# Expert blocks of 128 tokens instead of 256, with down products one block behind up products

## The diff under test

A block has 128 slots (MB = 128), so there are 71 instead of 39. A product of up weights now has 128 columns of tokens. TensorE's order within a turn is up products of block j, transposes of block j+1, down products of block j-1. The transposed rows, the Gelu results' fp16 parts, the PSUM banks of the up products and of the transposes have two buffers. ScalarE and VectorE work on halves of a block's hidden units (four groups of 128 rows at a time) instead of quarters. GpSimd no longer waits at the end of a scatter until it has landed but before the next scatter. A small table of the router moves into space in the weights' buffer.

```diff
@@ -33,8 +33,8 @@
 PT_W = 1280
 WORK = 57 * 1024
 
-MB = 256
-MT = MB // P
+MB = 128
+assert MB == P
 BLOCKS = (2 * N + E * (MB - 1)) // MB
 UNROLL = 2
...
@@ -177,8 +177,8 @@
         sig = carve_r([P, B * NT, E], F32)
         pick = carve_r([P, 2, B * NT, E], F32)
         key = carve_r([P, B * NT, E], F32)
-        behind = carve_2([P, 2 * MT * 2 * C], F16)
-        xg = behind.rearrange("p (u i c) -> p u i c", u=2, i=MT)
+        behind = carve_2([P, 4 * 2 * C], F16)
+        xg = behind[:, 0:2 * 2 * C].rearrange("p (u c) -> p u c", u=2)
         carve_r2 = carver(behind)
         picked = carve_r2([P, B * NT, E], F16)
...
@@ -927,48 +927,51 @@
             nc.vector.tensor_copy(slot_share[:], ps[:, 6, P:P + SLOTS // P]).then_inc(tokens_ready, 1)
             dve.wait_ge(tokens_ready, 3)
 
-            def block_in(j):
+            def block_in(j, u):
                 dve.wait_ge(xgT_done, at(j, 1, 1))
-                nc.vector.tensor_copy(xgT[:].rearrange("p k t -> p (k t)"), half(7)).then_inc(xgT_ready, 1)
-
-            def block_split(j):
-                for q in range(NF // 2):
-                    dve.wait_ge(m_gelu_ready, at(j, NF, 2 * q + 2))
-                    g = m_gelu[:, q % 2]
-                    nc.vector.tensor_copy(m_hi[:, 2 * q:2 * q + 2, :], g).then_inc(m_hi_ready, 1)
-                    dve.wait_ge(m_hi_ready, at(j, NF // 2, q + 1))
-                    nc.vector.tensor_tensor(m_lo[:, 2 * q:2 * q + 2, :], g, m_hi[:, 2 * q:2 * q + 2, :], ALU.subtract).then_inc(m_lo_ready, 1)
-
-            def block_out(j, u, count):
+                nc.vector.tensor_copy(xgT[:, u].rearrange("p k t -> p (k t)"), half(6 + u)[:, 0:2 * KC * MB]).then_inc(xgT_ready, 1)
+
+            def block_split(j, u, q):
+
+                dve.wait_ge(m_gelu_ready, at(j, NF, NF // 2 * (q + 1)))
+                f = slice(q * NF // 2, (q + 1) * NF // 2)
+                nc.vector.tensor_copy(m_hi[:, u, f, :], m_gelu[:, q]).then_inc(m_hi_ready, 1)
+                dve.wait_ge(m_hi_ready, at(j, 2, q + 1))
+                nc.vector.tensor_tensor(m_lo[:, u, f, :], m_gelu[:, q], m_hi[:, u, f, :], ALU.subtract).then_inc(m_lo_ready, 1)
+
+            def block_out(j, u, landed):
                 e = nc.vector.value_load(block_expert[0:1, bass.ds(j, 1)], min_val=0, max_val=E - 1)
-                nc.vector.tensor_copy(g_share[:], slot_share[:, bass.ds(j * MT, MT)]).then_inc(g_share_ready, 1)
+                nc.vector.tensor_copy(g_share[:, u, :], slot_share[:, bass.ds(j, 1)]).then_inc(g_share_ready, 1)
                 dve.wait_ge(m_out_done, at(j, 1, 1))
-                if count is not None:
-                    dve.wait_ge(added, 16 * MT * count)
-                nc.vector.tensor_tensor(m_y[:, u], ps[:, 4 + u, :].rearrange("p (i c) -> p i c", i=MT),
-                                        bdn[:, bass.ds(e, 1), :].to_broadcast([P, MT, C]), ALU.add).then_inc(y_sum_ready, 1)
+                if landed is not None:
+                    dve.wait_ge(added, 16 * landed)
+                nc.vector.tensor_tensor(m_y[:, u], ps[:, 4 + u, 0:C], bdn[:, bass.ds(e, 1), :].rearrange("p o c -> p (o c)"),
+                                        ALU.add).then_inc(y_sum_ready, 1)
                 dve.wait_ge(g_share_ready, at(j, 1, 1))
                 dve.wait_ge(y_sum_ready, at(j, 1, 1))
                 dve.sem_inc(passed, 1)
-                for i in range(MT):
-                    ins = nc.vector.tensor_scalar(m_y[:, u, i, :], m_y[:, u, i, :], g_share[:, i:i + 1], None, ALU.mult)
-                ins.then_inc(y_out_ready, 1)
-
-            block_in(0)
-            block_split(0)
+                nc.vector.tensor_scalar(m_y[:, u, :], m_y[:, u, :], g_share[:, u, 0:1], None, ALU.mult).then_inc(y_out_ready, 1)
+
+            def turn(j, u, first=False, last=False):
+
+                block_split(j, u, 0)
+                if not last:
+                    block_in(j + 1, 1 - u)
+                block_split(j, u, 1)
+                block_out(j - 1, 1 - u, None if first else j - 2)
+
+            block_in(0, 0)
+            block_split(0, 0, 0)
+            block_in(1, 1)
+            block_split(0, 0, 1)
             dve.wait_ge(bdn_loaded, 16)
-
-            def pair(it, first):
+            turn(1, 1, True)
+            turn(2, 0, True)
+            with dve.Fori(1, BLOCKS // 2 - 1) as it:
                 for u in range(2):
-                    j = it * 2 + u + 1
-                    block_in(j)
-
-                    block_out(j - 1, u, None if first else j - 2)
-                    block_split(j)
-
-            pair(0, True)
-            with dve.Fori(1, BLOCKS // 2) as it:
-                pair(it, False)
+                    turn(it * 2 + u + 1, 1 - u)
+            turn(BLOCKS - 2, 1)
+            turn(BLOCKS - 1, 0, last=True)
             block_out(BLOCKS - 1, 0, BLOCKS - 2)
 
         @block.scalar
@@ -1162,22 +1165,22 @@
                     shared(it * 2 + u)
 
 
-            def block_gelu(j):
+            def block_gelu(j, u, first=False):
                 e = nc.scalar.value_load(block_expert[0:1, bass.ds(j, 1)], min_val=0, max_val=E - 1)
                 for f in range(NF):
-                    q = f // 2
-                    if f % 2 == 0:
-                        sc.wait_ge(mh_done, at(j, NF // 2, q + 1))
-                    if q >= 2 and f % 2 == 0:
-                        sc.wait_ge(m_lo_ready, at(j, NF // 2, q - 1))
-                    sc.sem_inc(passed, 1)
-                    nc.scalar.activation(m_gelu[:, q % 2, f % 2, :], ps[:, q, (f % 2) * MB:(f % 2 + 1) * MB], ACT.Gelu,
+                    q, z = f // (NF // 2), f % (NF // 2)
+                    if z == 0 and not first:
+                        sc.wait_ge(m_lo_ready, at(j, 2, q - 1))
+                    if z == 0:
+                        sc.wait_ge(mh_done, at(j, 2, q + 1))
+                        sc.sem_inc(passed, 1)
+                    nc.scalar.activation(m_gelu[:, q, z, :], ps[:, 2 * u + q, z * MB:(z + 1) * MB], ACT.Gelu,
                                          bias=bup[:, bass.ds(e, 1), f:f + 1].rearrange("p o n -> p (o n)")).then_inc(m_gelu_ready, 1)
 
-            block_gelu(0)
+            block_gelu(0, 0, True)
             with sc.Fori(0, BLOCKS // 2) as it:
                 for u in range(2):
-                    block_gelu(it * 2 + u + 1)
+                    block_gelu(it * 2 + u + 1, 1 - u)
 
         @block.gpsimd
         def _(pool):
@@ -1349,36 +1352,37 @@
             pool.wait_ge(tokens_ready, 3)
 
             def gather(j, u):
-                nc.gpsimd.tensor_copy(g_token[:, u, :], tokens_u[:, 0, bass.ds(j * MT, MT)]).then_inc(g_token_ready, 1)
+                nc.gpsimd.tensor_copy(g_token[:, u, :], tokens_u[:, 0, bass.ds(j, 1)]).then_inc(g_token_ready, 1)
                 pool.wait_ge(g_token_ready, at(j, 1, 1))
                 pool.sem_inc(passed, 1)
-                for i in range(MT):
-                    nc.gpsimd.indirect_dma_start(xg[:, u, i, :], None, xh_dram,
-                                                 bass.IndirectOffsetOnAxis(g_token[:, u, i:i + 1], 0)).then_inc(gathered[u], 16)
-
-            def add(j, u):
-
-                nc.gpsimd.tensor_copy(g_dest[:], tokens_u[:, 1, bass.ds(j * MT, MT)]).then_inc(g_dest_ready, 1)
+                nc.gpsimd.indirect_dma_start(xg[:, u, :], None, xh_dram,
+                                             bass.IndirectOffsetOnAxis(g_token[:, u, :], 0)).then_inc(gathered[u], 16)
+
+            def add(j, u, first=False):
+
+                nc.gpsimd.tensor_copy(g_dest[:, u, :], tokens_u[:, 1, bass.ds(j, 1)]).then_inc(g_dest_ready, 1)
                 pool.wait_ge(g_dest_ready, at(j, 1, 1))
                 pool.wait_ge(y_out_ready, at(j, 1, 1))
+                if not first:
+                    pool.wait_ge(added, at(j, 16, 0))
                 pool.sem_inc(passed, 1)
-                for i in range(MT):
-                    nc.gpsimd.indirect_dma_start(res_dram, bass.IndirectOffsetOnAxis(g_dest[:, i:i + 1], 0),
-                                                 m_y[:, u, i, :], None, compute_op=ALU.add).then_inc(added, 16)
-                pool.wait_ge(added, at(j, 16 * MT, 16 * MT))
-                pool.sem_inc(passed, 1)
+                nc.gpsimd.indirect_dma_start(res_dram, bass.IndirectOffsetOnAxis(g_dest[:, u, :], 0),
+                                             m_y[:, u, :], None, compute_op=ALU.add).then_inc(added, 16)
+
+            def turn(j, u, first=False):
+                pool.wait_ge(xgT_done, at(j, 1, 1))
+                gather(j + 2, u)
+                add(j, u, first)
 
             gather(0, 0)
             gather(1, 1)
-            with pool.Fori(0, BLOCKS // 2 - 1) as it:
+            turn(0, 0, True)
+            turn(1, 1)
+            with pool.Fori(1, BLOCKS // 2 - 1) as it:
                 for u in range(2):
-                    j = it * 2 + u
-                    pool.wait_ge(xgT_done, at(j, 1, 1))
-                    gather(j + 2, u)
```

(78 more changed lines are left out.)

## The computation

```python
scores = sigmoid(x_flat @ gate_w.T + gate_bias)          # x_flat: 4096 x 256
top_scores, top_idx = top_k(scores, 2)
top_scores = top_scores / (top_scores.sum(-1, keepdims=True) + 1e-06)
w = zeros((T, E)).at[arange(T)[:, None], top_idx].add(top_scores)
h1 = einsum('th,efh->etf', x_flat, Wu) + bu[:, None, :]
a1 = gelu(h1, approximate=False)
y = einsum('etf,ehf->eth', a1, Wd) + bd[:, None, :]
combined = einsum('te,eth->th', w, y)
shared = (gelu(x_flat @ sWu.T + sbu) @ sWd.T + sbd) * 0.1
return combined + shared
```

## The kernel as it stood

| | us |
|---|---|
| median of 3 runs | 1600.29 |
| the profiled execution: span from first to last instruction | 1590.1 |
| TensorE busy (matmuls) | 1290.6, 81% |
| VectorE busy | 1108.5, 70% |
| ScalarE busy | 701.2, 44% |
| GpSimd busy | 818.9, 51% |
| mean granted TensorE clock | 0.929 |
| first transposes of the expert stage start at | 1124.07 |
| its last down product ends at | 1566.8 |

### Profiler output for the unedited kernel

One profiled execution on the slowest core, in us unless ns is written; L12 is line 12 of the kernel. 1 busy time (PEld: TensorE's weight loads), 2 busy tenths in 40 slices (PEclk: granted clock), 3 DMA queues, 4 the chain that ended last, 5 costly groups with the idle time before them and its releaser, 6 DMA issues.

```text
span 1590.1 us, 34467 instructions
## 1 busy us (share of the span) xinstructions
PE 1290.6 (81%) x10074; PEld 860.3 (54%) x10075; DVE 1108.5 (70%) x2888; ACT 701.2 (44%) x1342; POOL 818.9 (51%) x1274
## 2 busy tenths in 40 slices
PE   3777877878777778777778787788799999999993
PEld 2335335343343353433434454555688888888883
DVE  7878788779787887797874765676365555555562
ACT  4554754555547545555473333242132322323230
POOL 5453654545536545445364347757355554545451
PEclk9799897998999979989988899999899999999997
DMA  3100301103003021030020444552232223232234
GB/s 129 68 1 15 107 0 67 54 0 119 1 13 107 0 67 54 0 119 1 13 94 14 177 120 120 146 132 66 76 47 46 46 46 46 46 46 47 45 49 122
DMA packets 60629, 98.06 MB, mean 62 GB/s; under 512 B 7583, under 2 KB 51053, under 8 KB 58045
## 3 DMA queue, kind: packets, MB, share of 16 engines
q1 hardware_dynamic: 43533, 76.80, 15.0%
q0 software_dynamic: 17024, 20.53, 8.2%
HBM read 70.11 MB, written 31.60 MB: 64 GB/s over the span
## 4 chain that ended last, share of the span: by engine, by line
PE 48%; DVE 22%; issue 12%; ACT 7%; POOL 6%; DMA 2%; DVEq 1%; POOLq 0%; ACTq 0%; SPq 0%
PE ps L1718 13%; PE ps L1704 13%; PE ps L1470 4%; PE ps L1655 3%; PE ps L1515 3%; DVE ps L632 3%; PE ps L1644 2%; PE ps L1458 2%; ACT weights_region L1058 2%; DVE work_region L632 2%; PE ps L1436 2%; PE ps L1407 2%; ACT weights_region L1028 2%; POOL rstd L1192 2%; DVE stats L523 2%
## 5 line engine op out<-in xcount | busy, mean ns | idle before, releaser
L1174 ACT ACTIVATE work_region<-ps,bup 128x256 f32<-128x256 f32 x312 | 131.1, 471 | 327.3 <-PE ps L1704 323.5
L632 DVE CUSTOM_DVE_ANT_0 ps<-ps,work_region 128x512 f32<-128x512 f32 (+3 forms) x512 | 234.4, 526 | 14.1 <-PE ps L1436 13.6
L1718 PE MATMUL ps<-weights_region,work_region 128*128 x1872 | 218.6, 273 | 5.6 <-issue 1.2
L1704 PE MATMUL ps<-work_region,weights_region 128*128 128x256 f16 x1872 | 212.0, 274 | 1.1 <-DVE work_region L932 1.1
L1718 PEld LDWEIGHTS ps<-weights_region,work_region 128*128 128x128 f16 x1872 | 177.0, 98 | 38.4 <-issue 16.8
L1028 ACT ACTIVATE weights_region<-ps 128x512 f32<-128x512 f32 (+1 forms) x256 | 167.4, 700 | 68.1 <-PE ps L1458 63.4
L1704 PEld LDWEIGHTS ps<-work_region,weights_region 128*128 x1872 | 183.8, 98 | 23.1 <-issue 1.4
L1228 POOL TENSOR_SCALAR_AFFINE_SELECT weights_region<-weights_region 128x128 f32<-128x128 f32 x512 | 135.3, 296 | 82.8 <-ACT weights_region L1028 82.4
L1366 POOL DMA_INDIRECT res_dram<-work_region,g_dest x78 | 134.3, 1722 | 80.3 <-DVE work_region L954 62.7
L1436 PE MATMUL ps<-weights_region 128*128 128x512 f16 (+3 forms) x512 | 136.7, 358 | 30.7 <-DVE work_region L632 28.0
L1192 POOL TENSOR_TENSOR rstd<-mv,minus_half 128x1 f32<-128x1 f32 x96 | 61.4, 642 | 144.1 <-DVE mv L526 144.1
(11 more groups left out here) (152 smaller groups left out, 2400.9 us busy)
## 6 DMA issues: line engine op xcount, KB each, us to landing
work_region<-in_x SPq DMA_DIRECT2D x16, 512.0 KB, 5.4
weights_region<-in_ctx SPq DMA_DIRECT2D x8, 1024.0 KB, 5.6
weights_region<-in_ctxT SPq DMA_DIRECT2D x8, 1024.0 KB, 7.7
work_region<-in_wu SPq DMA_DIRECT2D x8, 1024.0 KB, 5.4
work_region<-in_wd SPq DMA_DIRECT2D x8, 1024.0 KB, 7.5
x_dram<-work_region SPq DMA_DIRECT2D x8, 512.0 KB, 2.9
xh_dram<-work_region SPq DMA_DIRECT2D x8, 512.0 KB, 2.9
xt_dram<-work_region SPq DMA_DIRECT2D x8, 512.0 KB, 3.9
```

The lines of the kernel that those rows point to most:

```text
L632: ins = nc.vector.tensor_tensor_reduce(ps[:, 3 + r, c:c + w], ps[:, 3 + r, c:c + w], mask[:, T - w:T], 1.0, -BIG, ALU.add, ALU.max, mx[:, ...
L1174: nc.scalar.activation(m_gelu[:, q % 2, f % 2, :], ps[:, q, (f % 2) * MB:(f % 2 + 1) * MB], ACT.Gelu, bias=bup[:, bass.ds(e, 1), f:f + 1]. ...
L1704: ins = nc.tensor.matmul(ps[:, f // 2, (f % 2) * MB:(f % 2 + 1) * MB], weights[:, 0, w, bass.ds(e, 1), c:c + P].rearrange("p o n -> p (o n)"),
L1718: ins = nc.tensor.matmul(ps[:, 4 + u, i * C:(i + 1) * C], a[:, f, i * P:(i + 1) * P], weights[:, 1, w, bass.ds(e, 1), f * C:(f + 1) * C].r ...
```

## Forecast, written ahead of the run

It took a loop through GpSimd as the bound, 11.4 us a turn: 68 turns (778 us), 12 us to the first down, 9 us for the last two, tail 2 us shorter, gave 1950 us; plus 25 for the clock, 1975, range 1890 to 2090.

## Timing with the edit

Change in run time: +33.1%.

| | before | after |
|---|---|---|
| median of 4 runs, us | 1599.38 | 2128.98 (2120.1 to 2134.91) |
| ratio | | 1.331, 95% interval 1.327 to 1.334: slower |
| profiled execution: span, us | 1590.1 | 2129.9 (its own time 2131.85) |
| first transposes of the expert stage, us | 1124.1 | 1146.7 |
| last down product ends, us | 1566.8 | 2107.6 |

The spans differ by 539.8 us: 22.6 us before the expert stage's first transposes, 518.2 us in the stage (442.7 us became 960.9), and 1.0 us less behind it. The medians differ by 529.6 us.

The account below looks back on a forecast made before the run.

Parts of the forecast that it names:

- the other way that the forecast weighed: Expert stage: rows land early, up products cover the loop, TensorE's 6.2 us a turn give 1597 us; chance 0.03 faster.
- T and down(j+1) add 3.2 us: Loop's TensorE part: transposes and down products add 3.2 us to 8.2 us, making 11.4 us a turn.
- 25 us for the clock: Expert stage: TensorE idles nearly half of each turn, granted clock may fall in part, lengthening down products; 25 us added.
- 8.2 us through VectorE, GpSimd and the landing: Loop from end of down(j) to T(j+3): sum and scaling, scatter, index copy, gather and rows landing take 8.2 us.
- the forecast's terms: Expert stage: 778 us for 68 turns, 12 us to the first down, 9 us for the last two.
- 68 turns at 11.4 us: Expert stage: the loop through GpSimd sets 11.4 us a turn against TensorE's 6.4 of work; 68 turns are 778 us.
- 71 small blocks alone would be about even: Expert stage without the loop: 71 turns of some 6.4 us TensorE work, 450 us in all against 439 now.

## Looking back

### Why the prediction missed its range

The forecast was right in direction and in mechanism: the kernel became slower because its blocks went round a loop through GpSimd. It said 1975 us, at most 2090; 2129 us were measured. A turn, below, is TensorE's work between the up products of one block and those of the next: 48 up products, four transposes, 24 down products.

**The main cause.** In the changed kernel the gather of block j+3 stands in GpSimd's stream behind the scatter of block j, and that waits for the down products of block j. These now come one block later, so that only the up products of one block, 3.2 us, lie between them and the transposes that need the rows, while VectorE's sum, the scatter, the gather and the landing take 7.7 us. TensorE waited 339.7 us for gathered rows. With the gather issued ahead of the scatter, and nothing else changed, the kernel took 1790.7 us instead of 2129.0: 338 of the 530 us. With TensorE's order put back instead, and VectorE's to match, it took 1813.2 us, and the wait was gone as well. So the other way that the forecast weighed, up products that cover the loop, is not what happened.

**The step that failed: "T and down(j+1) add 3.2 us", and 25 us for the clock.** The forecast put the loop at 8.2 us through VectorE, GpSimd and the landing, and 3.2 us for transposes and down products at full clock. The first part was close: 7.7 us. The second took 5.7 us: transposes at a granted clock of 0.50, which is 1.2 GHz, after 4.6 us in which TensorE had done nothing, then a gap of 0.5 us, then down products that began at that level and ended at 2.4 GHz, 4.67 us instead of the 2.8 us that half of a block of 256 had suggested. The up products behind them ran at 1.00. This came in every turn: from 1200 to 2000 us a transpose took 262 ns at least and 311 ns in the median, against 219 ns in the kernel before, and the mean clock from 1124 to 2109 us was 0.75. The forecast had named the clock, but as something that "may fall in part", for 25 us. With 56 products of no use put into each wait, the clock stayed at 1.00 and the kernel took 2007.8 us: 121 us less for more work, where the forecast had 25 us for the clock in all. The Trainium skill, "TensorE: Matmul & The Clock Gate", section "HAM oscillation — how this bites in real kernels", describes a loop that waits for a DMA in each step and starts every step at the lower clock; this trace agrees, with 0.50 in the transposes of each turn that was looked at.

**The sum.** 68 turns at 13.7 us where 11.4 were forecast are 156 us. Another 22.6 us came where none was forecast: the expert stage began at 1146.7 us instead of 1124.1. Together that is 179 us, less the 25 us allowed for the clock: 154 us, the distance from 1975 to 2129. That it comes out to the microsecond is luck. The stage took 960.9 us where the forecast's terms give 799, which is 162 us and not 156; the spans of the two profiles differ by 540 us and the medians by 530; and 68 turns at 11.4 us are 775 us, where the forecast wrote 778. The transposes and down products came out 2.5 us a turn longer and the part through VectorE and GpSimd 0.5 us shorter than forecast, so the two errors offset each other in part.

**A step that was wrong but hidden.** The forecast said that 71 small blocks alone would be about even: 6.4 us of work for TensorE in a turn, up products at 3.8 us at most. With the loop taken away a turn took 8.7 us at full clock, of which the up products took 4.19. The up products, 128 columns each, took 87 ns apiece where their addresses came from a register with the expert's number, and 59 ns where they were constants; the gaps of 0.5 to 0.9 us at the loads of that number vanished too, and the kernel went from 1790.7 to 1573.7 us (with all blocks on expert 0, so its output is another, and the weights no longer change from block to block; that was not tried apart). In the changed kernel itself this was worth only 14 us, since TensorE stood waiting anyway, and in the kernel before 8 us, since a product of 256 columns takes 0.11 us and hides the issue of the next, at most 0.087 us. So the 191 us that stayed after the loop was opened (1790.7 against the 1599 us of before; 196 against the same chip's 1594.5) are the cost of issue, and the later start, less what narrower blocks save: 71 blocks of 128 have 9,088 slots where 39 of 256 had 9,984, and with constant addresses the small blocks ended 15 us ahead of the large ones (1573.7 and 1588.9 us, one run each, on two chips on which the kernel before took the same time within 0.4 us).

**What stays open.** Why the expert stage begins later. All six traces with blocks of 128 have it begin at 1140.1 to 1146.7 us, both with blocks of 256 at 1124.1 and 1127.5, so it belongs to the change. In the traces, GpSimd waits 48.3 us instead of 33.9 for the scatters of the table of slots to land, the read of that table takes until 6.9 us after its issue instead of 2.5, and the router ends 2.6 us later. Why these writes land more slowly was not tried.

### What to carry to other kernels

Before moving a stage one block later, follow each in-order stream around the loop that it closes: a load issued behind a store inherits the store's wait, and its slack shrinks with every reordering elsewhere. Price such a loop with its work at the lower clock, as the trace shows it behind idle time of the matmul engine. And before halving a tile, compare the new length of one product with the time that its issue takes when addresses come from registers: here 59 ns against 87.

### What the runs showed of the hardware

- Up products of 128 x 128 by 128 columns with a register in the address went out one per 87 ns, and 59 ns with constants, at the same granted clock of 1.00. The Trainium skill, "TensorE: Matmul & The Clock Gate", section "Wait — 56ns, not 53.3ns?", has 55.6 ns for back-to-back products of 128 columns at the full clock; the products with constant addresses come near that, those with registers don't.
- In the changed kernel the same up products with register addresses took only 67 ns each (3.23 us for 48). Counted in stretches of half a microsecond, 12 or 13 of them are in the array at first, as many as with constant addresses (12 or 13), and then 8 or 9, as many as with the gather first (8 or 9). The rows give the stretch, its length, TensorE's busy time with the number of these products, and the clock:

```profile
1411.22:1411.72 0.50, 0.50 (x12) 1.00 0.00 0
1411.72:1412.22 0.50, 0.50 (x13) 1.00 0.00 0
1412.22:1412.72 0.50, 0.50 (x13) 1.00 0.00 0
1412.72:1413.22 0.50, 0.50 (x9) 1.00 0.00 0
1413.22:1413.72 0.50, 0.50 (x8) 1.00 0.00 0
```

So their issue had run ahead while the slower down products were in the array, and the lead was used up after half to two thirds of them. Two other turns of this kernel show the same drop; what sets the length of the lead was not tested.

- The gap ahead of the down products fell away with constant addresses in the changed kernel, but the down products then ran 5.33 us instead of 4.44, 222 ns each, and the turn stayed as long: they came earlier after the idle time, and the clock recovered no sooner.
- GpSimd's copy of 128 indices took 0.18 us at the start of the stage and 0.68 to 1.03 us in the turns, where it starts 0.5 us before the record of the scatter ahead of it ends. With the gather first it took 0.74 us with VectorE idle beside it (1309.25 to 1309.99 us) and ended 0.2 us behind the scatter, so most of the time is that overlap with the scatter. The copies of 1.03 us ran beside a subtraction of VectorE and ended with it; one conversion of VectorE took 0.67 us there instead of 0.43. That the two engines hold each other up was not tested.
